# Attention scores from a 96-row stack of hi and lo parts instead of a block-diagonal K

**Profiler page.** The page is one execution under the profiler, slowest core; times in us unless marked ns, Lnnn a source line. Parts: engine busy times, 40 slices in busy tenths (PEclk is TensorE's granted clock), DMA queues, the critical chain, the costliest instruction groups (busy, mean ns, idle before and its releaser), DMA issues.

```text
span 3310.0 us, 79176 instructions
## 1 busy us (share of the span) xinstructions
PE 2937.8 (89%) x25216; PEld 2623.9 (79%) x25216; DVE 2552.2 (77%) x5948; ACT 1789.9 (54%) x6982; POOL 1450.1 (44%) x1941
## 2 busy tenths in 40 slices
PE   0006999999999999999999999999999999999998
PEld 0005888888888888888888888888888888888887
DVE  8986777777778777877878787777877787787874
ACT  1004665555556565656556555556656565555654
POOL 3002544444444444544444444444444454444443
PEclk9999999999999999999999999999999999999999
DMA  9751111101110111111101110111011111110110
GB/s 300 236 164 23 24 27 24 27 18 27 24 27 21 24 24 27 22 24 24 27 21 24 24 27 18 27 25 27 21 24 24 26 22 24 24 27 21 24 21 11
DMA packets 115868, 130.37 MB, mean 39 GB/s; under 512 B 13408, under 2 KB 103776, under 8 KB 115424
## 3 DMA queue, kind: packets, MB, share of 16 engines
q1 hardware_dynamic: 99488, 101.84, 13.6%
q0 software_dynamic: 6144, 16.79, 1.8%
q10 hardware_dynamic: 9792, 6.24, 0.7%
HBM read 74.48 MB, written 16.78 MB: 28 GB/s over the span
## 4 chain that ended last, share of the span: by engine, by line
PE 80%; DVE 9%; issue 6%; ACT 3%; DMA 1%; POOL 1%; DVEq 0%; SPq 0%; POOLq 0%; ACTq 0%
PE b_g L854 9%; PE b_g L856 8%; PE b_g L855 8%; PE b_pt L887 6%; PE b_s L856 5%; PE b_s L855 5%; PE b_s L854 5%; PE b_y L854 5%; PE b_y L855 4%; PE b_ct L902 4%; PE b_y L856 4%; PE b_s L873 3%; DVE lows L569 3%; PE b_m L1021 2%; PE b_ct L1002 1%
## 5 line engine op out<-in xcount | busy, mean ns | idle before, releaser
L457 ACT ACTIVATE early<-b_s,nm 128x128 f32<-128x128 f32 x2048 | 725.5, 367 | 343.1 <-DVE nm L651 335.5
L376 POOL TENSOR_TENSOR hh_lo<-late,hh_hi 128x256 fp32r<-128x256 f32 x640 | 476.4, 744 | 675.6 <-ACT hh_hi L470 669.6
L854 PE MATMUL b_g<-z2T_hi,gu_w_hi 128*128 128x256 f32 x2560 | 763.5, 298 | 0.0
L856 PE MATMUL b_g<-z2T_hi,gu_w_lo 128*128 128x256 f32 x2560 | 718.7, 281 | 0.0
L855 PE MATMUL b_g<-z2T_lo,gu_w_hi 128*128 128x256 f32 x2560 | 715.8, 280 | 0.0
L372 POOL TENSOR_TENSOR late<-late 128x256 f32<-128x256 f32 x512 | 388.9, 760 | 662.1 <-ACT late L537 313.1
L695 DVE SCALAR_TENSOR_TENSOR late<-late,b_g 128x256 f32<-128x256 f32 x640 | 267.7, 418 | 381.0 <-ACT late L545 380.9
L854 PEld LDWEIGHTS b_g<-z2T_hi,gu_w_hi 128*128 128x128 f32 x2560 | 487.6, 190 | 29.4 <-issue 24.8
L855 PEld LDWEIGHTS b_g<-z2T_lo,gu_w_hi 128*128 128x128 f32 x2560 | 487.8, 191 | 0.0
L856 PEld LDWEIGHTS b_g<-z2T_hi,gu_w_lo 128*128 128x128 f32 x2560 | 486.4, 190 | 0.0
L457 ACT ACTIVATION_READ_ACCUMULATOR early<-b_s,nm 128x1 f32 x2048 | 416.0, 203 | 0.0
(11 more groups left out here) (150 smaller groups left out, 7255.2 us busy)
## 6 DMA issues: line engine op xcount, KB each, us to landing
early<-in_table SPq DMA_DIRECT2D x58, 866.5 KB, 4.4
kbd<-early SPq DMA_DIRECT2D x512, 64.0 KB, 2.5
out<-late SPq DMA_DIRECT2D x64, 256.0 KB, 2.1
late<-in_table,gi POOLq DMA_INDIRECT x128, 2.9
late<-in_down ACTq DMA_DIRECT2D x1, 1024.0 KB, 11.1
late<-in_gate ACTq DMA_DIRECT2D x2, 512.0 KB, 9.6
late<-in_up ACTq DMA_DIRECT2D x2, 512.0 KB, 9.9
late<-in_wq ACTq DMA_DIRECT2D x1, 256.0 KB, 5.7
```

The costliest lines, as they stand in the source:

```text
L376: pool.tensor_tensor(hh[1][:, u % HBUF, :], hw[:, u % 2, :], hh[0][:, u % HBUF, :].bitcast(F32), ALU.subtract).then_inc(h_lo, 1)
L457: act.activation(pr[:, q % PRS, j, :], b_s[q % 2][:, SEQ * j:SEQ * j + SEQ], ACT.Exp, bias=nm[:, q, j:j + 1], accum_out=sm[:, s, hd:hd + 1 ...
L854: pe.matmul(dst, lhs[0], rhs[0], start=start, stop=False, **kw)
L856: return pe.matmul(dst, lhs[1], rhs[0], start=False, stop=stop, **kw)
```

**Starting point.**

- time, median of 3 runs: 3309.23 us (3305.65 to 3310.52)
- profiled execution: its own time / its span: 3311.83 / 3310.0 us
- TensorE matmul busy: 2937.8 us (89%)
- VectorE busy: 2552.2 us (77%)
- ScalarE busy: 1789.9 us (54%)
- GpSimd busy: 1450.1 us (44%)
- the chain that ended last: TensorE 80%, VectorE 9%, issue 6%, ScalarE 3%, DMA 1%
- mean granted TensorE clock: 0.988 of full

**Reference program.**

```python
h = layernorm(quantised_table[ids] + base_pe)           # D = 256
z = layernorm(h)
q, k, v = heads(z @ Wq.T + bq), heads(z @ Wk.T + bk), heads(z @ Wv.T + bv)   # 16 heads of 16
scores = einsum('bqhd,bkhd->bhqk', q, k) / 4            # masked: j <= i
attn = softmax(where(mask, scores, -1e4)) + 1e-9
h = h + einsum('bhqk,bkhd->bqhd', attn, v) @ Wo.T + bo
z2 = layernorm(h)
h = h + top6_of_8_experts(z2) + shared_expert(z2)
```

**Patch.**

`kbd` goes. Rows of the Q and K weights are reordered on the host, so that each pair of heads can be stacked. K and Q, each with high and low part, are written to DRAM (`k_rows`, `q_rows`) and read back into `kst` (six transfers) and `qst` (three), both with 96 rows: row 6d + 3o + b of `kst` holds dimension d of head o of the pair, with b picking hi, lo, hi; `qst` holds hi, hi, lo in the same rows. One 96-row matmul of 256 columns then makes both heads' scores of a pair with all three products. A score step is the mask and two such matmuls. The high and low parts of Q are taken in slot 9 instead of 10.

```diff
-        zT, qT = pair("zT", [P, KT, GT]), pair("qT", [P, KT, GT])
-        kT = early_view(2, GS, KT, SEQ)
-        kbd = sb("kbd", [P, 2, GS, KT, HT, SEQ], F32R)
+        qT_both = sb("qT", [P, 2, KT, GT], F32R)
+        k_rows = nc.dram_tensor("k_rows", (2, KT, P, GT), F32, kind="Internal").ap()
+        q_rows = nc.dram_tensor("q_rows", (2, KT, P, GT), F32, kind="Internal").ap()
+        kT = early_view(2, KT, GT)
+        kst = sb("kst", [P, 2, PAIRS, GT], F32R)
+        qst = sb("qst", [P, PAIRS, GT], F32R)
...
                     sp.wait_ge(k_ready, at(e, KT, KT))
                     if later(e):
+                        sp.wait_ge(kst_ready, at(e - 1, KST, KST))
                         sp.wait_ge(s_done, at(e - 1, STEPS, STEPS))
-                    for j in range(HT):
-                        sp.dma_start(kbd[DK * j:DK * j + DK, :, :, :, j, :].bitcast(F32).rearrange("p c s t n -> p (c s t) n"),
-                                     kT[DK * j:DK * j + DK].rearrange("p c s t n -> p (c s t) n")).then_inc(kbd_ready, 16)
+                    sp.dma_start(k_rows.rearrange("c t p n -> p (c t) n"), kT.rearrange("p c t n -> p (c t) n")).then_inc(k_rows_in, 16)
+                    sp.wait_ge(q_ready, at(e, KT, KT))
+                    if later(e):
+                        sp.wait_ge(qst_ready, at(e - 1, QST, QST))
+                    sp.dma_start(q_rows.rearrange("c t p n -> p (c t) n"),
+                                 qT_both[:].bitcast(F32).rearrange("p c t n -> p (c t) n")).then_inc(q_rows_in, 16)
+                    sp.wait_ge(k_rows_in, at(e, 16, 16))
+                    for o in range(2):
+                        for block, part in ((0, 0), (1, 1), (2, 0)):
+                            sp.dma_start(kst[3 * o + block:STACK:6, o, :, :].bitcast(F32).rearrange("p (t i) n -> p t (i n)", t=KT),
+                                         k_rows[part].rearrange("t (d o i) n -> o d t (i n)", o=2, d=DK)[o]).then_inc(kst_ready, 16)
+                    sp.wait_ge(q_rows_in, at(e, 16, 16))
+                    for block, part in ((0, 0), (1, 0), (2, 1)):
+                        sp.dma_start(qst[block:STACK:3].bitcast(F32).rearrange("p (t i) n -> p t (i n)", t=KT),
+                                     q_rows[part].rearrange("t (r i) n -> r t (i n)", r=2 * DK)).then_inc(qst_ready, 16)
...
                 if q == 0:
-                    pe.wait_ge(q_ready, at(a, KT, KT))
-                    pe.wait_ge(kbd_ready, at(a, KBD, KBD))
+                    pe.wait_ge(qst_ready, at(a, QST, QST))
+                    pe.wait_ge(kst_ready, at(a, KST, KST))
...
                 pe.matmul(b_s[q % 2][:], ident_b[:], mask_b[:].unsqueeze(1).broadcast_to([P, 4, P]), start=True, stop=False)
-                t, heads = c // 2, slice(c % 2 * 4, c % 2 * 4 + 4)
-                m = passes(b_s[q % 2][:], [x[:, t, SEQ * s:SEQ * s + SEQ] for x in qT],
-                           [kbd[:, part, s, t, heads, :].rearrange("p j n -> p (j n)") for part in range(2)], start=False)
+                for k in range(2):
+                    m = pe.matmul(b_s[q % 2][:, GT * k:GT * k + GT], qst[0:STACK, 2 * c + k, SEQ * s:SEQ * s + SEQ],
+                                  kst[0:STACK, :, 2 * c + k, SEQ * s:SEQ * s + SEQ], start=False, stop=(k == 1))
```

More of the change, by code:

```diff
@@ L36 @@
 QUADS = HEADS // 4
+PAIRS = HEADS // 2
+STACK = 3 * 2 * DK
 STEPS = GS * QUADS
@@ L157, in build @@
         rs1, rs2, rs3 = (sb(n, [P, GS]) for n in ("rs1", "rs2", "rs3"))
-        zT, qT = pair("zT", [P, KT, GT]), pair("qT", [P, KT, GT])
-        kT = early_view(2, GS, KT, SEQ)
-        kbd = sb("kbd", [P, 2, GS, KT, HT, SEQ], F32R)
+        zT = pair("zT", [P, KT, GT])
+        qT_both = sb("qT", [P, 2, KT, GT], F32R)
+        qT = [qT_both[:, part] for part in range(2)]
+        k_rows = nc.dram_tensor("k_rows", (2, KT, P, GT), F32, kind="Internal").ap()
[3 more added lines that the diff above has]
+        qst = sb("qst", [P, PAIRS, GT], F32R)
         v_s = late_view(GS, D)
@@ L213, in build @@
             "stats2", "mean2", "var2", "rstd2", "z_ready", "hb_ready"))
-        z_posed, zT_hi, zT_ready, k_done, k_hi, k_ready, kbd_ready = (sem(n) for n in (
-            "z_posed", "zT_hi", "zT_ready", "k_done", "k_hi", "k_ready", "kbd_ready"))
-        q_done, q_hi, q_ready = (sem(n) for n in ("q_done", "q_hi", "q_ready"))
+        z_posed, zT_hi, zT_ready, k_done, k_hi, k_ready, kst_ready = (sem(n) for n in (
+            "z_posed", "zT_hi", "zT_ready", "k_done", "k_hi", "k_ready", "kst_ready"))
+        q_done, q_hi, q_ready, qst_ready = (sem(n) for n in ("q_done", "q_hi", "q_ready", "qst_ready"))
+        k_rows_in, q_rows_in = sem("k_rows_in"), sem("q_rows_in")
         v_done, v_ready, vpad_ready, vs_done, vs_ready = (sem(n) for n in (
@@ L233, in build @@
         ROUTE = 12
-        KBD = 16 * HT
+        KST, QST = 16 * 6, 16 * 3
         W_LOADS = 16 * 28
@@ L311, in _ @@
             pool.memset(p10[:, :, E + 1:E + 2], -2.0).then_inc(consts, 1)
-            pool.memset(kbd[:].bitcast(F32), 0.0).then_inc(consts, 1)
+            pool.memset(kst[:].bitcast(F32), 0.0).then_inc(consts, 1)
             pool.memset(rT[:].bitcast(F32), 0.0).then_inc(consts, 1)
@@ L510, in step @@
                             if later(e):
-                                act.wait_ge(kbd_ready, at(e - 1, KBD, KBD))
+                                act.wait_ge(kst_ready, at(e - 1, KST, KST))
                             for kt in range(KT):
-                                act.activation(kT[:, 0, :, kt, :].bitcast(F32R),
-                                               b_s[1][:, GT * kt:GT * kt + GT].rearrange("p (s n) -> p s n", s=GS),
+                                act.activation(kT[:, 0, kt, :].bitcast(F32R), b_s[1][:, GT * kt:GT * kt + GT],
                                                ACT.Identity, bias=bk_s[:, kt:kt + 1]).then_inc(k_hi, 1)
@@ L518, in step @@
                         act.activation(wT[0:PARTS * E, :], b_m[0:PARTS * E, 0:GT // 2].bitcast(BF16), ACT.Copy).then_inc(wT_ready, 1)
+                    if e is not None and t == 9:
+                        act.wait_ge(q_done, at(e, 1, 1))
+                        if later(e):
+                            act.wait_ge(qst_ready, at(e - 1, QST, QST))
+                        for kt in range(KT):
+                            act.activation(qT[0][:, kt, :], b_s[0][:, GT * kt:GT * kt + GT], ACT.Identity,
+                                           bias=bq_s[:, kt:kt + 1]).then_inc(q_hi, 1)
                     if a is not None and t == 10:
@@ L524, in step @@
                         act.activation(cu.rearrange("p s n -> p (s n)"), b_ct[:], ACT.Copy).then_inc(cu_ready, 1)
[L525 to L530, removed]
                     if f is not None and 9 <= t < 9 + E // 2:
@@ L747, in step @@
                             dve.wait_ge(k_hi, at(e, KT, KT))
-                            dve.scalar_tensor_tensor(kT[:, 1, :, kt, :].bitcast(F32R),
-                                                     b_s[1][:, GT * kt:GT * kt + GT].rearrange("p (s n) -> p s n", s=GS),
-                                                     bk_s[:, kt:kt + 1], kT[:, 0, :, kt, :],
+                            dve.scalar_tensor_tensor(kT[:, 1, kt, :].bitcast(F32R), b_s[1][:, GT * kt:GT * kt + GT],
+                                                     bk_s[:, kt:kt + 1], kT[:, 0, kt, :],
                                                      ALU.add, ALU.subtract).then_inc(k_ready, 1)
@@ L753, in step @@
                         keep_pT(a, t - 2)
+                    if e is not None and t == 9:
+                        for kt in range(KT):
+                            dve.wait_ge(q_hi, at(e, KT, KT))
+                            dve.scalar_tensor_tensor(qT[1][:, kt, :], b_s[0][:, GT * kt:GT * kt + GT],
+                                                     bq_s[:, kt:kt + 1], qT[0][:, kt, :].bitcast(F32),
+                                                     ALU.add, ALU.subtract).then_inc(q_ready, 1)
                     if f is not None and t == 5:
@@ L791, in step @@
                             stat2(e)
[L792 to L797, removed]
                     if f is not None and t == 8:
@@ L1064 @@
     c = np.ascontiguousarray
+    order = np.arange(D).reshape(KT, PAIRS // KT, 2, DK).transpose(0, 3, 2, 1).reshape(-1)
     arrays = {
@@ L1067 @@
         "gamma": L0_tok_gamma, "beta": L0_tok_beta,
-        "wq": c(np.asarray(L0_attn_Wq).T), "bq": c(np.asarray(L0_attn_bq).reshape(KT, P).T), "wk": c(np.asarray(L0_attn_Wk).T), "bk": c(np.asarray(L0_attn_bk).reshape(KT, P).T),
+        "wq": c(np.asarray(L0_attn_Wq)[order].T), "bq": c(np.asarray(L0_attn_bq)[order].reshape(KT, P).T),
+        "wk": c(np.asarray(L0_attn_Wk)[order].T), "bk": c(np.asarray(L0_attn_bk)[order].reshape(KT, P).T),
         "wv": c(np.asarray(L0_attn_Wv).T), "bv": L0_attn_bv, "wo": c(np.asarray(L0_attn_Wo).T), "bo": L0_attn_bo,
```

**After the run.** Change in run time: +3.5%.

| | before | after |
|---|---|---|
| time, median (range) | 3309.88 us (3305.65 to 3311.69) | 3426.46 us (3421.13 to 3430.99) |
| ratio, 95% interval | | 1.0354 (1.0333 to 1.0374) |
| profiled execution: its own time / its span | 3311.83 / 3310.0 us | 3421.13 / 3419.3 us |
| TensorE matmul busy | 2937.8 us | 2806.3 us |
| mean granted TensorE clock | 0.988 | 0.979 |

The kernel is 3.5% slower, although TensorE's modelled busy time fell by 132 us. The page of the kernel after, in the order of its parts: busy time, the chain that ended last, groups of instructions (busy, mean ns | idle before, releaser), DMA issues (median us from issue to landing).

What follows compares the result with a forecast made beforehand. The prediction took TensorE to bound the steady state: 3.2 us gained less about 1 us of stall, put at net 2.0 of 46.6 us per group, times 64, 130 us, giving 3180 us, range 3075 to 3310.

Steps and rivals of the forecast that it cites:

- 3.2 us gained: Score steps: halving TensorE's work saves 3.7 us per group of eight steps, of which 85%, 3.2 us, was counted.
- about 1 us lost per group: Before a group's first scores: TensorE stands about 1 us, as transfers take about 11.2 us against 10.2 available.
- The step that failed: Score stretch: TensorE, busy 28.39 of 29.00 us, bounds it, so time taken from TensorE counts until VectorE's chain limits.
- 85% of 238: Score steps over the whole kernel: 0.46 us saved in each of 512, 238 us, with 85% counted.
- the right question of VectorE: Score stretch: whether VectorE's chain becomes the limit; 22.56 us of work in about 25.3 costs some gain, 85% kept.
- The second step that failed: From K ready to the last read's landing: write, issues and landing take 10.6 us, about 11.2 with latency and bytes.
- the write of K: Start of the transfers: storing 512 KB of K to DRAM, estimated at 3.0 us.
- the eight issues before the last: Transfer queue: eight of the nine reads' issues at 0.64 us each, before the last read.
- the landing of the last read: End of the transfers: the last read lands about 2.5 us after its issue.
- the stall would be hidden where the loop turns over: First scores at the loop's turn: TensorE's stand of about 1 us is hidden there anyway.
- the unlikely case: Before first scores: chain of 14 us or more, 4 us stand, clock drop adding about 1.6; slower given 0.18.
- strongest way to the slower side: Nine reads queue up: 5.6 us lost per group against 3.2 gained, ending at 3460 us; slower given 0.18.

**Why the prediction was wrong.**

The prediction was 3180 us; 3426 were measured. It reckoned 3.2 us gained and about 1 us lost per group of 46.6 us, net 2.0 us faster; measured is 117 us / 64 = 1.8 us slower.

**The step that failed is that TensorE bounds the score slots because it is busy 28.39 of 29.00 us there**, and it is the larger error. Cutting the score matmuls to one pass on the otherwise unchanged old kernel, the same saving on TensorE, gained 39 us, not 203 (85% of 238). The eight score slots took as long as before: from the first row maximum to the eighth 25.2 us, in the old kernel and with the short scores. In the first of these slots the pace is that of a ring of two engines: VectorE takes a row maximum, ScalarE does four exponentials, the high part of the expert product and a tanh, and VectorE's gating needs the tanh and comes ahead of its next maximum. One turn is 3.64 us in the old kernel and 3.62 in the new. TensorE's work fitted into that pace and was nearly as long over the whole stretch, so it looked full and the chain ran through it. Taking the maximum over half the keys alone gained 54 us, and both cuts together 125: each had been covered by the other engine. The Trainium skill's page "Perfetto Trace Analysis", section Identifying the Most-Contended Engine, says that the share of time in which matmuls are busy does not tell well how close TensorE is to its peak, and names the busy share of weight loads as one better measure. No run here measures the distance to the peak; weight loads were busy 24.61 of the same 29.00 us (85%), and the cut gained 1.2%, so neither share foretold what it was worth.

**The prediction asked the right question of VectorE and answered it by busy share.** It reckoned 22.56 us of VectorE work in 25.3 us and kept 85% of the gain. But the ring counts ScalarE's part as well: about 2.1 of its 3.62 us pass between the end of a maximum and the start of the next gating, and VectorE stood for 1.56 us of them, waiting for the tanh.

**The second step that failed is the price of the transfers: 11.2 us from K ready to the last landing, against 10.2 available.** On average the chain took 12.8 us. Two terms were right or nearly so: the write of K was estimated at 3.0 us and took 3.01, the eight issues before the last at 5.12 and took 5.40. The mis-sized term is the landing of the last read. It was given 2.5 us, the time of a 64 KB transfer, and about 0.6 more for DRAM and bytes, a term that no run shows by itself; the 256 KB read took 4.36. So away from the loop's turn TensorE stood not 1.0 but 2.4 us (median). Leaving the transfers out of the new kernel brings it from 3426 to 3268 us: **these 158 us are why the kernel is slower.** The stall they make before the first scores is the main cause: 183.7 us in all, where the old kernel stood 53.0 at the same place. With three of the nine reads left out the new kernel took 3311 us, level with the old one, and with nine reads of half the bytes 3321.

**That the stall would be hidden where the loop turns over was right.** At the 13 turns the old kernel's first mask matmul waited 43.9 us for its own instructions, 3.4 us each, and the new one waits 3.5 us there.

**The drop of the clock stood in the prediction only as part of the unlikely case.** In one group TensorE stood for 2.96 us, and the granted clock then read 0.81 and 0.50 in the next two stretches of 2 us. It fell so at the first scores in 27 of 60 groups, and in 13 of 60 in the old kernel. Over the span, the full-speed time withheld rose from 3310.0 x 0.012 = 40 us to 3419.3 x 0.021 = 72 us, so I estimate at most about 32 us of the loss.

Per group the sum closes: 0.6 gained by the short scores, 2.0 of new stall (183.7 less 53.0, over 64) and up to 0.5 for the clock make 1.4 to 1.9 us slower; 1.8 were measured. How the 158 us divide between stall and clock is this sum's account; no run separates them. A slip in the prediction's own sum changed little: 3.2 gained less 1.0 lost is 2.2 us, not 2.0. The prediction's strongest way to the slower side was this one, a longer chain with the clock's drop, at 3460 us. It overstated the stall (4 us) and also the gain (3.2), and so came near the time for partly wrong reasons.

**What to carry to other kernels.**

When an engine is 98% busy, look for a ring among the other engines with the same period before counting its work as time: follow one slot from an instruction to its next occurrence, and compare that with the engine's own steps. A cut that buys compute with latency must be priced at the point where the next work starts in order: here 10.2 us were free, and the 2.6 us more cost three to four times what the cut gave (158 us against 39 to 46). Price a burst of transfers as the row of its issues plus the landing of the last one, and take that landing from a transfer of its size and shape: the 256 KB read took 4.36 us where a 64 KB transfer had suggested 2.5.

**What the runs showed of the hardware.**

The time that the issuing queue spends on a transfer did not follow its bytes. A 512 KB write from 128 partitions took 0.36 us, a 128 KB read to 16 strided partitions and a 256 KB read to 32 of them 0.59 to 0.60 us, and the same reads at half the bytes still mostly 0.59. Some single issues took more than twice that (1.39 us in the group shown); why was not looked into. The landing of the reads went with their bytes: medians of 2.3 us at 64 KB, 2.5 and 2.7 at 128 KB and 3.9 at 256 KB. It was not bytes alone, since a 256 KB store in the same kernel landed in 2.2 us. The last of a burst landed alike behind eight reads and behind five, 4.36 and 4.47 us on average.

The length of TensorE's stand alone did not tell whether its clock would fall. In the new kernel a stand of 2.04 us was followed by 0.58 of the full clock over the next 4 us, and one of 3.30 us by 1.00.
